# Two key blocks per change of product kind, and first maxima over three PSUM banks, in a Perceiver's cross attentions

### What does this kernel compute?

```python
q = (queries @ Wq + bq).reshape(B, L, N_HEADS, HEAD_DIM).transpose(0, 2, 1, 3)   # L = 256
k = (keys @ Wk + bk).reshape(B, S, N_HEADS, HEAD_DIM).transpose(0, 2, 1, 3)      # S = 4096
v = (values @ Wv + bv).reshape(B, S, N_HEADS, HEAD_DIM).transpose(0, 2, 1, 3)
scores = jnp.einsum('bhld,bhsd->bhls', q, k) * SCALE
weights = jax.nn.softmax(scores, axis=-1)
out = jnp.einsum('bhls,bhsd->bhld', weights, v)
```

### What was edited?

The loop goes in pairs of steps: two `shift`, the plain scores of both steps, then the two `mix` of the pair before. The weight buffers become four (`HELD`). The first maxima are taken straight from PSUM, three banks (`WIDE`) in one reduction, with two sets of three banks in turn; the scans, ScalarE's copies and their buffers go. The plain scores in the loop keep their three banks and their waits.

```diff
@@ -1544,24 +1544,25 @@
     CUT = S // BANK
     STEPS = NG * ST
     RING = 10
-    PAIRS = GROUP * TT * CUT // 2
+    WIDE = 3
+    HELD = 4
     tiles = [(h, t, c) for h in range(GROUP) for t in range(TT) for c in range(CUT)]
     per_head = TT * CUT
+    firsts = [range(a, min(a + WIDE, len(tiles))) for a in range(0, len(tiles), WIDE)]
     waiting, rest = values.early + WAITING, LATE - WAITING
-    values_beside = lambda j: range(waiting + rest * j // PAIRS, waiting + rest * (j + 1) // PAIRS)
+    values_beside = lambda j: range(waiting + rest * j // len(firsts), waiting + rest * (j + 1) // len(firsts))
     stack_in = [core.counter(f"stack_in{i}") for i in range(RING)]
-    shifted, weighed, mixed, scored, top, best, turned, placed, out_, ones_in, paired, copied, topped = (core.counter(x) for x in (
-        "shifted", "weighed", "mixed", "scored", "top", "best", "turned", "placed", "put", "ones_in", "paired", "copied", "topped"))
+    shifted, weighed, mixed, scored, top, best, turned, placed, out_, ones_in, first_scored, first_top = (core.counter(x) for x in (
+        "shifted", "weighed", "mixed", "scored", "top", "best", "turned", "placed", "put", "ones_in", "first_scored", "first_top"))
     queries_in = core.counter("queries_in")
     with core.scratch() as sb:
         ks = sb("ks", [STACK + ROWS_M, RING, S], BF16)
-        pT = sb("pT", [P, 2, GROUP * T])
+        pT = sb("pT", [P, HELD, GROUP * T])
         pm = sb("pm", [P, GROUP * TT, CUT])
         m, left = sb("m", [P, GROUP * TT]), sb("left", [P, GROUP * TT])
         m3 = sb("m3", [P, GROUP * TT, ROWS_M], BF16)
         bf_bank = core.bank[6].bitcast(BF16)
-        copy = [a[:].rearrange("p a b -> p (a b)") for a in (core.xn, core.xnT)]
-        highest = pT[:].rearrange("p a (b c) -> p (a b) c", c=BANK)
+        flat = pm[:].rearrange("p a b -> p (a b)")
         with core.block() as block:
             @block.sync
             def _(sp):
@@ -1577,17 +1578,17 @@
 
             @block.tensor
             def _(pe):
-                def score_pair(j):
-
-                    h, t, c = tiles[2 * j]
-                    if 2 * j % per_head == 0:
-                        pe.wait_ge(*stack_in[h].reached(16 * STACK_DMAS))
-                    if j >= 3:
-                        pe.wait_ge(*topped.reached(j - 2))
-                        pe.wait_ge(*copied.reached(j - 2))
-                    for bank, cut in ((4 + j % 3, c), (j % 3, c + 1)):
-                        nc.tensor.matmul(core.bank[bank][:, :], qs[0:STACK, h, t * P:(t + 1) * P],
-                                         ks[0:STACK, h, cut * BANK:(cut + 1) * BANK], start=True, stop=True).then_inc(*paired.step())
+                def first_scores(j):
+
+                    if j >= 2:
+                        pe.wait_ge(*first_top.reached(j - 1))
+                    for b, a in enumerate(firsts[j]):
+                        h, t, c = tiles[a]
+                        if a % per_head == 0:
+                            pe.wait_ge(*stack_in[h].reached(16 * STACK_DMAS))
+                        last = nc.tensor.matmul(core.bank[4 * (j % 2) + b][:, :], qs[0:STACK, h, t * P:(t + 1) * P],
+                                                ks[0:STACK, h, c * BANK:(c + 1) * BANK], start=True, stop=True)
+                    last.then_inc(*first_scored.step())
 
                 def score(g, a):
 
@@ -1618,7 +1619,7 @@
                         pe.wait_ge(*placed.reached(g + 1))
                         pe.wait_ge(*ones_in.reached(1))
                     if i == 0:
-                        pe.wait_ge(*copied.reached(PAIRS))
+                        pe.wait_ge(*values.kept.reached(ST, since=values.since[1]))
                     if i >= 2:
                         pe.wait_ge(*weighed.reached(i - 1))
                     for h in range(GROUP):
@@ -1637,49 +1638,48 @@
                     for h in range(GROUP):
                         at = (g * GROUP + h) * VW
                         last = nc.tensor.matmul(core.bank[7][32 * h:32 * h + 32, 0:T],
-                                                values.vp[:, k, at:at + 32], pT[:, i % 2, h * T:(h + 1) * T],
+                                                values.vp[:, k, at:at + 32], pT[:, i % HELD, h * T:(h + 1) * T],
                                                 start=k == 0, stop=k == ST - 1)
                     last.then_inc(*mixed.step())
 
                 for v in range(values.early, values.early + WAITING):
                     values.make(pe, v, banks=(3, 7))
                 pe.wait_ge(*queries_in.reached(16 * SLOTS))
-                for j in range(PAIRS):
-                    score_pair(j)
+                for j in range(len(firsts)):
+                    first_scores(j)
                     for v in values_beside(j):
                         values.make(pe, v, banks=(3, 7))
                 turn(0)
                 early = ST - 2
                 for g in range(NG):
-                    for k in range(ST):
+                    for k in range(0, ST, 2):
                         shift(g, k)
+                        shift(g, k + 1)
                         if g + 1 < NG:
                             if k < early:
-                                for a in range(len(tiles) * k // early, len(tiles) * (k + 1) // early):
+                                for a in range(len(tiles) * k // early, len(tiles) * (k + 2) // early):
                                     score(g + 1, a)
-                            if k == ST - 1:
+                            if k == ST - 2:
                                 turn(g + 1)
-                        if g * ST + k >= 1:
-                            mix(*divmod(g * ST + k - 1, ST))
-                mix(NG - 1, ST - 1)
+                        for i in range(g * ST + k - 2, g * ST + k):
+                            if i >= 0:
+                                mix(*divmod(i, ST))
+                for k in range(ST - 2, ST):
+                    mix(NG - 1, k)
 
             @block.scalar
             def _(act):
                 stack_queries(act, qs, qd, queries_in)
                 for v in range(values.early, values.early + WAITING):
                     values.keep(act, v, banks=(3, 7))
-                for j in range(PAIRS):
-                    act.wait_ge(*paired.reached(2 * j + 2))
-                    if j >= 2:
-                        act.wait_ge(*topped.reached(j - 1))
-                    nc.scalar.copy(copy[j % 2], core.bank[j % 3]).then_inc(*copied.step())
+                for j in range(len(firsts)):
                     for v in values_beside(j):
                         values.keep(act, v, banks=(3, 7))
                 for i in range(STEPS):
                     act.wait_ge(*shifted.reached(i + 1))
-                    if i >= 2:
-                        act.wait_ge(*mixed.reached(i - 1))
-                    nc.scalar.activation(pT[:, i % 2, :].rearrange("p (a b) -> p a b", b=BANK),
+                    if i >= HELD:
+                        act.wait_ge(*mixed.reached(i - HELD + 1))
+                    nc.scalar.activation(pT[:, i % HELD, :].rearrange("p (a b) -> p a b", b=BANK),
                                          core.psum[:, 2 * (i % 2):2 * (i % 2) + 2, :], ACT.Exp,
                                          scale=scale).then_inc(*weighed.step())
 
@@ -1692,15 +1692,12 @@
                     nc.vector.tensor_copy(oT[:, g, :], core.bank[7][:, 0:T]).then_inc(*out_.step())
 
                 def first_maxima():
-                    for i in range(GROUP * TT):
-                        for c in range(CUT // 2):
-                            j = i * CUT // 2 + c
-                            dve.wait_ge(*paired.reached(2 * j + 1))
-                            dve.wait_ge(*copied.reached(j + 1))
-                            nc.vector.tensor_tensor_scan(highest[:, c, :], core.bank[4 + j % 3], copy[j % 2], LOWEST,
-                                                         ALU.max, ALU.max).then_inc(*topped.step())
-                        dve.wait_ge(*topped.reached((i + 1) * CUT // 2))
-                        chain(nc.vector.tensor_reduce(m[:, i:i + 1], highest[:, :, BANK - 1], AX.X, ALU.max, negate=True))
+                    for j, cut in enumerate(firsts):
+                        dve.wait_ge(*first_scored.reached(j + 1))
+                        nc.vector.tensor_reduce(flat[:, cut.start:cut.stop], core.psum[:, 4 * (j % 2):4 * (j % 2) + len(cut), :],
+                                                AX.X, ALU.max).then_inc(*first_top.step())
+                    dve.wait_ge(*first_top.reached(len(firsts)))
+                    chain(nc.vector.tensor_reduce(m[:], pm[:], AX.X, ALU.max, negate=True))
 
                 def maxima(g):
                     for a in range(len(tiles)):
```

### What did one profiled run look like?

The page is one execution under the profiler, slowest core; times in us unless marked ns, Lnnn a source line. Parts: engine busy times, 40 slices in busy tenths (PEclk is TensorE's granted clock), DMA queues, the critical chain, the costliest instruction groups (busy, mean ns, idle before and its releaser), DMA issues. The chain is left out here.

```text
span 2489.7 us, 34660 instructions
## 1 busy us (share of the span) xinstructions
PE 1840.3 (74%) x12492; PEld 1094.7 (44%) x12492; DVE 1509.0 (61%) x3573; ACT 1181.4 (47%) x1827; POOL 594.0 (24%) x232
## 2 busy tenths in 40 slices
PE   4458998764699953899689964795776767664599
PEld 4433444453344443786334422352343434332378
DVE  4958862677678432223488713255999999955500
ACT  2445664425466720113356642054777777741332
POOL 2660000013500000000500000000777777770000
PEclk9779997877899955899899976895888898876789
DMA  4281300003812014141722123134111111000222
GB/s 114 64 161 23 67 12 18 18 16 106 141 32 47 1 43 150 57 165 62 156 48 52 27 89 136 68 113 76 26 27 26 27 27 26 1 1 2 91 88 96
DMA packets 97467, 155.70 MB, mean 63 GB/s; under 512 B 19573, under 2 KB 80840, under 8 KB 90763
## 3 DMA queue, kind: packets, MB, share of 16 engines
q1 hardware_dynamic: 96523, 150.28, 23.5%
q10 hardware_dynamic: 768, 3.15, 0.8%
HBM read 126.39 MB, written 27.00 MB: 62 GB/s over the span
## 5 line engine op out<-in xcount | busy, mean ns | idle before, releaser
L2213 PE MATMUL psum<-ident,I-16510p 128*128 128x128 f32 x1024 | 197.9, 326 | 154.1 <-POOL I-16510p L2293 154.1
L2293 POOL TENSOR_TENSOR I-16510p<-I-16510p,I-16509s 128x1024 f32<-128x1024 f32 x96 | 228.8, 2384 | 182.3 <-DVE I-16509s L2337 180.3
L2303 DVE MAX8 I-16511cand<-I-16509s 128x8 f32<-128x128 f32 x768 | 235.6, 372 | 26.7 <-ACT I-16509s L2249 26.7
L2213 PEld LDWEIGHTS psum<-ident,I-16510p 128*128 128x128 f32 x1024 | 132.6, 163 | 218.0 <-POOL I-16510p L2293 178.7
L1507 PE MATMUL psum<-area,ctxT 128*128 128x256 f32 x512 | 148.3, 429 | 41.9 <-PEq L97 40.7
L1682 ACT ACTIVATE I-1118pT<-psum 128x1024 f32<-128x1024 f32 x128 | 131.1, 1024 | 64.3 <-PE psum L1626 62.6
L1682 ACT ACTIVATE I-6308pT<-psum 128x1024 f32<-128x1024 f32 x128 | 131.1, 1024 | 63.6 <-PE psum L1626 62.0
L1682 ACT ACTIVATE I-11860pT<-psum 128x1024 f32<-128x1024 f32 x128 | 131.1, 1024 | 62.8 <-PE psum L1626 61.1
L1507 PEld LDWEIGHTS psum<-area,ctxT 128*128 128x128 f32 x512 | 111.3, 220 | 79.7 <-issue 58.4
L1710 DVE TENSOR_REDUCE I-1119pm<-psum 128x1 f32<-128x512 f32 x192 | 122.3, 686 | 25.0 <-PE psum L1603 25.0
L1710 DVE TENSOR_REDUCE I-6309pm<-psum 128x1 f32<-128x512 f32 x192 | 122.3, 686 | 24.7 <-PE psum L1603 24.7
(11 more groups left out here) (647 smaller groups left out, 4172.9 us busy)
## 6 DMA issues: line engine op xcount, KB each, us to landing
I-15059up_w<-in_L_ffn_w SPq DMA_DIRECT2D x8, 1024.0 KB, 11.6
I-15060down_w<-in_L_ffn_w SPq DMA_DIRECT2D x8, 1024.0 KB, 11.4
I-30649up_w<-in_L_ffn_w SPq DMA_DIRECT2D x8, 1024.0 KB, 5.0
I-30650down_w<-in_L_ffn_w SPq DMA_DIRECT2D x8, 1024.0 KB, 7.9
I-10323up_w<-in_L_ffn_w1T SPq DMA_DIRECT2D x8, 896.0 KB, 4.7
I-10324gated_w<-in_L_ffn_w3T SPq DMA_DIRECT2D x8, 896.0 KB, 7.0
I-10325down_w<-in_L_ffn_w2T SPq DMA_DIRECT2D x8, 896.0 KB, 9.1
key_parts<-I-256part SPq DMA_DIRECT2D x48, 128.0 KB
```

What stands on the lines that cost most here:

```text
L2213: last = nc.tensor.transpose(core.bank[4 + i % 2][:, k * P:(k + 1) * P], p[:, n % 2, (4 * c + k) * P:(4 * c + k + 1) * P], core.ident[:])
L2293: nc.gpsimd.tensor_tensor(p[:, n % 2, at], p[:, n % 2, at], s[n % SB][:, at], ALU.mult).then_inc(*picked.step())
L2303: last = nc.vector.max(cand[:, n % 2, 8 * c:8 * c + 8], sets[:, c, :])
```

### How long did it take before?

| | |
|---|---|
| time, median of 3 runs (lowest, highest) | 2494.01 us (2492.93, 2494.35) |
| span of the profiled execution | 2489.7 us |
| PE, DVE, ACT, POOL busy | 74%, 61%, 47%, 24% |
| exponentials (line 1682), per layer | 128 x 1024 ns = 131.1 us |
| reductions beside the loop (line 1710), per layer | 192 x 686 ns, 122.3 us busy |
| strip products (line 1639), per layer | 1024 matmuls, 82.1 to 82.8 us |
| shifted scores of layer 0 start | 203.2 to 394.4 us |
| shifted scores of layers 1 and 2 start | 685.0 to 876.0 and 1271.5 to 1461.2 us |

### What did the forecast say?

TensorE was taken as the bound in the strip loop of the first three cross attentions. Terms +54 - 22 = +32 us, less some for partial absorption, gave 2520 us, range 2490 to 2548; slower: 0.79.

### Did it help?

The kernel now needs 0.99% more time.

The changed kernel takes 2519.73 us (median, 2518.3 to 2521.54) against 2494.18 us: a ratio of 1.0099, 95% interval 1.0085 to 1.0114, slower by 1.0%. The spans of the two profiled executions are 2519.0 and 2489.7 us.

The account below looks back on a forecast made before the run.

Parts of the forecast that it names:

- The stall per pair: Strip loop: four plain scores in a row on three banks stall TensorE 0.53 us; a fifth adds 0.39 us.
- The saving per pair: Strip loop: two blocks per change into the strip products save about 0.2 us per pair of steps.
- The sum over the loop: Pairs with four cost about +0.3 us, with five +0.7; about +6 us a group, three groups in three layers: +54 us.
- the hand-overs: Between groups: two strip products instead of one cover the hand-over, about 0.5 us, nine times: -5 us.
- The fourth group: Group without plain scores: pairs become bound by ScalarE and save some 0.15 us, sixteen in each layer: -7 us.
- The first maxima: Maximum over three banks against scans: about equal or some 3 us better per layer; with earlier start -10 us in all.
- The other side: Strip loop: plain scores drift, no stall; 0.2 us times about 190 pairs and other gains make 2435 us; faster: 0.16.
- The allowance: Strip loop: some taken off the sum of +32 us for the stall being partly absorbed, giving 2520 us.

### Why was the prediction right?

The kernel became slower by 25.6 us (2494.18 to 2519.73 us), and the forecast was 2520 us.

The kernel's main loop makes three kinds of products on TensorE: shifted scores, plain scores (whose row maxima VectorE reduces from PSUM for the next group of heads) and strip products with the values, which use the array in four strips of 32 columns, so that TensorE changes from one kind of product to the other and back. The change makes the products of two steps, a pair, behind each other. The main cause of the loss is that four or five plain scores in a row now overrun the three PSUM banks that they take in turn. TensorE waits for the reduction of the first before it can write the fourth: 0.42 us until the reduction starts, 0.69 us of reduction and 0.06 us to restart, 1.17 us where 0.64 us of streaming would do. This was shown from both sides. With only the rows of four and five put into the kernel before, it took 2572.24 us, 77 us more; with the scores in the changed kernel put back, two or three behind each step's shifted scores, it took 2458.29 us, 61 us less than the changed kernel and 37 us less than the kernel before. More banks for the plain scores were not tried. The Trainium skill ("Perfetto Trace Analysis", section "Matmuls") asks that independent groups rotate through PSUM banks so that the emptying of one overlaps the next group's matmuls. The trace agrees and adds the limit: rotation over three banks covers a run of three; at the fourth TensorE stood still for 0.53 us.

Point by point:

- *The stall per pair.* Forecast 0.53 us for four scores in a row and 0.39 us more for the fifth, by durations of the kernel before; the trace of the changed kernel has 1.17 - 0.64 = 0.53 us, and 0.60 - 0.21 = 0.39 us for the fifth. Nothing absorbed it: VectorE waits 0.89 us before each row of reductions because it has none to do while TensorE makes the other products.
- *The saving per pair.* Forecast 0.20 us from one change into the strip products less; measured 0.25 us. The forecast took the shifted scores' 0.45 us as the time of 1,024 columns without a change; two plain scores stream in 0.43 us (2 x 0.21), so the strip products' 0.57 and the plain scores' 0.53 us each held 0.02 us more of a change than was priced. What was saved is 0.14 us at the strip products and 0.10 at the plain scores, and nothing worth naming at the shifted scores (0.89 us for two, 0.90 before). The Trainium skill ("TensorEngine Tiling (Array Packing)", section "Key Properties") says that a change of tiling mode drains TensorE. The trace agrees that a change costs time, and gives the price here: 0.25 us for a change into the strips and back.
- *The sum over the loop.* Forecast +54 us less 5 us at the hand-overs, +49; the three groups of three layers grew by 49.5 us. A pair with four costs 3.38 instead of 3.10 us, one with five 3.97 instead of 3.31. With 11 and 4 of them in each of nine groups that is some +51 us, which leaves about 2 us and not 5 for the hand-overs; that the sum is met to half a microsecond is two misses that cancel.
- *The fourth group* of heads in each layer, without plain scores: forecast -7 us over three layers, measured -10.3 us. Its pairs are held by ScalarE's exponentials, as was said, but save 2.30 - 2.10 = 0.20 us per two exponentials instead of the 0.15 us of the forecast.
- *The first maxima*, those of the group that has no loop to lie beside: forecast -10 us, measured -9.0 us in the trace. Three banks in one reduction take 1.66 us, about the 1.68 us that one and a half scans took; what is won is mostly the small reductions behind every fourth scan (each put the next scan off by 0.30 us, eight in a layer) and the copies that the first scan waited for. With these first maxima alone and the old loop the kernel took 2480.5 us, 14.5 us less. Its trace, of an execution 6.7 us below that median, has a span 17.6 us shorter: 8.4 us in the stage itself, 2.8 us in groups that start at the lower clock and 6.3 us behind the third cross attention, where the code is the same. How much of the rest belongs to the change stays open.
- *The other side*, that the scores drift until the banks are free in time and the kernel ends near 2435 us: nothing of it appears. The order on TensorE is fixed, every row begins with empty banks, and its fourth score waits.
- *The allowance* of 6 us for a stall partly absorbed (from +32 to 2520 us, +26) had no ground in the trace: nothing was absorbed. Without it the sum gives 2526 us; that the forecast meets the median of 2519.73 us to 0.3 us is luck; the stall that decides it came as forecast. The stages sum to 49.5 - 10.3 - 9.0 = +30.2 us and the spans of the profiled executions differ by 29.3 us; that the medians differ by 25.6 us is within the scatter, for executions of one kernel differ here by up to 8.3 us.

### What carries over to other kernels?

Grouping work to save a change of mode also groups the buffers that it fills: before batching, compare the longest run of one producer with the number of its buffers, and price the overrun by the consumer's latency, not its throughput. VectorE had 2.48 us of reductions in a pair of 3.38 us and still held TensorE up. If another independent product can stand in the middle of the run, as the second shifted scores could here, the change is saved and most of the stall goes; for four scores the three buffers then nearly sufficed, for five they did not.

### What did the runs show that was not expected?

Even with two or three plain scores behind each step's shifted scores, TensorE still waits in each pair. A pair with four takes 2.94 us, where the changed kernel's 3.38 us less its stall of 0.53 would be 2.85; a pair with five takes 3.53 us, more than the 3.31 us of the kernel before. So that order gains only 0.6 us in a full-speed group with plain scores (50.28 against 50.88 us). And a stage whose code is the same in all kernels, the part behind the third cross attention, took 1020.5 to 1031.9 us in five programs, each traced once; a difference of a few us in a total can't be put down to a change without looking at the stage itself.
